# Two fp32 chunks of a layer's matmul in three fp32r passes each, with their parts made on ScalarE and VectorE

## The diff under test

For all groups from the third on (62 of 64) the first two fp32 chunks are multiplied in three fp32r passes. ScalarE copies each product to fp32r (`high`), and VectorE subtracts the copy from the product (`low`). The weights' parts are made once at the start. The slots of the first three chunks move: from 14, 21 and 28 of the period's 32 to 19, 26 and 29; the copies stand at slots 8 and 15, the subtractions at 10 and 17.

```diff
+PASSES = 2
 def layer1_slots():
...
         elif n == 2:
             places, far, relu = [-9, -6, -3, 2, 4], (-8, -5), (6, 7, 9)
+            split = [(-19, -17), (-15, -14)]
         else:
-            places, far, relu = [-18, -11, -4, 2, 4], (-8, -5), (6, 7, 9)
+            places, far, relu = [-13, -6, -3, 2, 4], (-8, -5), (6, 7, 9)
+            split = [(-24, -22), (-17, -15)]
...
+        for i, (hi, lo) in enumerate(split):
+            z_hi[start + hi], z_lo[start + lo] = (n, i), (n, i)
...
+            def high(g, i):
+                act.wait_ge(z_ready, (g - 2) * FULL + i + 1)
+                if g > 2:
+                    act.wait_ge(chunk_done, (g - 1) * CHUNKS + i + 1)
+                act.activation(z_hi[:, i, :], chunk(g % 2, SPLIT[i]), ACT.Copy).then_inc(z_hi_ready, 1)
...
                     if at in P_HI_AT:
                         relu_high(P_HI_AT[at])
+                    if at in Z_HI_AT:
+                        high(*Z_HI_AT[at])
...
+            def low(g, i):
+                dve.wait_ge(z_hi_ready, (g - 2) * PASSES + i + 1)
+                dve.tensor_tensor(z_lo[:, i, :], chunk(g % 2, SPLIT[i]), z_hi[:, i, :].bitcast(F32), ALU.subtract)\
+                    .then_inc(z_lo_ready, 1)
...
+                    if at in Z_LO_AT:
+                        low(*Z_LO_AT[at])
...
                     i = SPLIT.index(k)
-                    if g > 1:
-                        pe.wait_ge(z_ready, (g - 2) * FULL + i + 1)
+                    if g > 1 and i < PASSES:
+                        pe.wait_ge(z_lo_ready, (g - 2) * PASSES + i + 1)
+                        pe.matmul(c_ps[:, :], w0_hi[:, i, :], z_hi[:, i, :], start=(k == 0), stop=False)
+                        pe.matmul(c_ps[:, :], w0_hi[:, i, :], z_lo[:, i, :], start=False, stop=False)
+                        last = pe.matmul(c_ps[:, :], w0_lo[:, i, :], z_hi[:, i, :], start=False, stop=False)
                     else:
...
```

More of the change, by code:

```diff
@@ L64, in layer1_slots @@
 def layer1_slots():
-    chunks, far_hi, far_lo, p_hi, p_lo, sum1 = {}, {}, {}, {}, {}, {}
+    chunks, far_hi, far_lo, p_hi, p_lo, sum1, z_hi, z_lo = {}, {}, {}, {}, {}, {}, {}, {}
     for n in range(1, GROUPS):
@@ L69, in layer1_slots @@
         if n == 1:
-            places, far, relu = [4, 6, 8, 10, 11], (6, 8), (13, 13, 14)
+            places, far, relu, split = [4, 6, 8, 10, 11], (6, 8), (13, 13, 14), []
         elif n == 2:
             places, far, relu = [-9, -6, -3, 2, 4], (-8, -5), (6, 7, 9)
+            split = [(-19, -17), (-15, -14)]
         else:
-            places, far, relu = [-18, -11, -4, 2, 4], (-8, -5), (6, 7, 9)
+            places, far, relu = [-13, -6, -3, 2, 4], (-8, -5), (6, 7, 9)
+            split = [(-24, -22), (-17, -15)]
         chunks.update((start + s, (n, k)) for k, s in enumerate(places))
@@ L77, in layer1_slots @@
             table[start + s] = n
-    return chunks, far_hi, far_lo, p_hi, p_lo, sum1
-CHUNKS_AT, FAR_HI_AT, FAR_LO_AT, P_HI_AT, P_LO_AT, SUM1_AT = layer1_slots()
+        for i, (hi, lo) in enumerate(split):
+            z_hi[start + hi], z_lo[start + lo] = (n, i), (n, i)
+    return chunks, far_hi, far_lo, p_hi, p_lo, sum1, z_hi, z_lo
+CHUNKS_AT, FAR_HI_AT, FAR_LO_AT, P_HI_AT, P_LO_AT, SUM1_AT, Z_HI_AT, Z_LO_AT = layer1_slots()
 XE_SLOT, T_SLOT, XT_SLOT = 13, 16, 18
@@ L127, in dlrm_tower @@
         z = sb("z", [P, 2, FULL, COLS])
+        z_hi = sb("z_hi", [P, PASSES, COLS], F32R)
+        z_lo = sb("z_lo", [P, PASSES, COLS], F32R)
+        w0_hi = sb("w0_hi", [P, PASSES, N1], F32R)
+        w0_lo = sb("w0_lo", [P, PASSES, N1], F32R)
         z_far = sb("z_far", [P, 2, COLS])
@@ L214, in dlrm_tower @@
         z_ready = sem("z_ready")
+        z_hi_ready = sem("z_hi_ready")
+        z_lo_ready = sem("z_lo_ready")
+        w0_hi_ready = sem("w0_hi_ready")
+        w0_lo_ready = sem("w0_lo_ready")
         z_far_ready = sem("z_far_ready")
@@ L481, in _ @@
             act.wait_ge(w0_summed, 1)
+            act.activation(w0_hi[:, :, :], w0_sum[:, 0:PASSES, :], ACT.Copy).then_inc(w0_hi_ready, 1)
             act.activation(w0_far_part[:, :, :], w0_sum[:, FULL:FULL + 2, :], ACT.Copy).then_inc(w0_far_hi_ready, 1)
@@ L648, in _ @@
             dve.tensor_tensor(w0_sum[:, :, :], w0_sb[:, 0, :, :], w0_sb[:, 1, :, :], ALU.add).then_inc(w0_summed, 1)
+            dve.wait_ge(w0_hi_ready, 1)
+            dve.tensor_tensor(w0_lo[:, :, :], w0_sum[:, 0:PASSES, :], w0_hi[:, :, :].bitcast(F32), ALU.subtract)\
+                .then_inc(w0_lo_ready, 1)
             dve.wait_ge(w0_far_hi_ready, 1)
@@ L727, in multiply_chunk @@
                     i = SPLIT.index(k)
-                    if g > 1:
-                        pe.wait_ge(z_ready, (g - 2) * FULL + i + 1)
-                    else:
-                        pe.wait_ge(first_z, g * FULL + i + 1)
-                    last = pe.matmul(c_ps[:, :], w0_sum[:, ORDER[k], :], chunk(g % 2, k),
-                                     start=(k == 0), stop=(k == CHUNKS - 1))
+                    if g > 1 and i < PASSES:
[3 more added lines that the diff above has]
+                        last = pe.matmul(c_ps[:, :], w0_lo[:, i, :], z_hi[:, i, :], start=False, stop=False)
+                    else:
+                        if g > 1:
+                            pe.wait_ge(z_ready, (g - 2) * FULL + i + 1)
+                        else:
+                            pe.wait_ge(first_z, g * FULL + i + 1)
+                        last = pe.matmul(c_ps[:, :], w0_sum[:, ORDER[k], :], chunk(g % 2, k),
+                                         start=(k == 0), stop=(k == CHUNKS - 1))
                 last.then_inc(chunk_done, 1)
@@ L823, in _ @@
             pe.wait_ge(w0_summed, 1)
+            pe.wait_ge(w0_lo_ready, 1)
             pe.wait_ge(w0_far_ready, 1)
```

## The computation

```python
e = stack([tbl_f[ids[:, f]] for f in range(32)], axis=1)   # 1024 x 32 x 32
x0, prev, outs = e, e, []
for W in (filter_0, filter_1):                             # each layer has 128 outputs
    z = einsum('bhd,bmd->bhmd', x0, prev).reshape(b, h * m, d)
    cur = relu(einsum('bpd,pn->bnd', z, W[0]))
    prev = cur
    outs.append(cur)
z = sum(concatenate(outs, axis=1), axis=-1)
h = maximum(concatenate([z, dense_ctx], axis=1) @ W_top1 + b_top1, 0.0)
h = maximum(h @ W_top2 + b_top2, 0.0)
y = h @ W_top3
```

## Where the time went without the edit

| what | before |
|---|---|
| time, median of 3 runs | 1741.91 us (1741.18 to 1742.21) |
| the profiled execution: its own time, its span | 1742.77 us, 1740.9 us |
| busy of the span: TensorE, VectorE, ScalarE, GpSimd | 97%, 85%, 85%, 80% |
| idle of ScalarE and VectorE between 800 and 1000 us | 23.2 us, 24.1 us |
| fp32 chunks of layer 1 (L732), instructions, busy | 512 records for 256 chunks, 260.6 us |
| granted TensorE clock | 1.00 |

### Profiler output for the unedited kernel

How to read it: one execution, slowest core, us unless ns; L and a number is a source line. 1 busy time by engine, 2 the same in 40 slices (tenths; PEclk the granted TensorE clock), 3 DMA queues, 4 the chain that set the end, 5 groups by cost and what they waited for, 6 DMA issues and landing times.

```text
span 1740.9 us, 27145 instructions
## 1 busy us (share of the span) xinstructions
PE 1687.5 (97%) x6935; PEld 1291.5 (74%) x6935; DVE 1483.1 (85%) x3966; ACT 1482.7 (85%) x5364; POOL 1386.4 (80%) x1149
## 2 busy tenths in 40 slices
PE   0899999999999999999999999999999999999998
PEld 0677777777777777777777777777777777777776
DVE  2688898888888888888889889888889888888895
ACT  2688888888888898888888898888888888888895
POOL 7789888888888888888888888888888886667650
PEclk9999999999999999999999999999999999999999
DMA  4312122122212212212212221221221221221100
GB/s 108 104 62 83 47 78 82 60 65 82 72 53 82 80 45 81 82 46 79 82 53 71 82 67 58 82 76 49 82 82 45 79 82 48 71 79 59 60 1 1
DMA packets 86943, 117.56 MB, mean 68 GB/s; under 512 B 14801, under 2 KB 37073, under 8 KB 86786
## 3 DMA queue, kind: packets, MB, share of 16 engines
q1 hardware_dynamic: 78594, 111.62, 19.9%
q0 software_dynamic: 8192, 4.21, 1.4%
HBM read 107.52 MB, written 8.26 MB: 67 GB/s over the span
## 4 chain that ended last, share of the span: by engine, by line
PE 92%; DVE 3%; POOL 2%; issue 2%; ACT 1%; DMA 0%; DVEq 0%; ACTq 0%
PE g_ps L748 26%; PE g_ps L749 26%; PE g_ps L747 26%; PE c_ps L732 12%; POOL emb L333 2%; DVE run L569 2%; DVE run L577 1%; PE c_ps L725 1%; ACT scaled L439 1%; PE xt_ps L717 0%; ACT g_ps L448 0%; PE g_ps L821 0%; PE g_ps L786 0%; PE g_ps L788 0%; PE g_ps L787 0%
## 5 line engine op out<-in xcount | busy, mean ns | idle before, releaser
L439 ACT ACTIVATE scaled<-g_ps,emb 128x128 f32<-128x128 f32 x3072 | 893.3, 421 | 38.5 <-PE g_ps L749 37.9
L747 PE MATMUL g_ps<-w_hi,p_hi 128*128 128x512 f32 x2048 | 907.3, 443 | 3.6 <-DVE run L577 1.9
L749 PE MATMUL g_ps<-w_hi,p_lo 128*128 128x512 f32 x2048 | 802.2, 392 | 0.0
L748 PE MATMUL g_ps<-w_lo,p_hi 128*128 128x512 f32 x2048 | 801.5, 391 | 0.0
L448 ACT ACTIVATE g_ps<-g_ps,emb 128x128 f32<-128x128 f32 x2048 | 593.4, 389 | 158.1 <-PE g_ps L749 158.1
L569 DVE SCALAR_TENSOR_TENSOR run<-g_ps,emb,run 128x128 f32<-128x128 f32 x2048 | 575.9, 343 | 56.5 <-PE g_ps L749 22.2
L347 POOL TENSOR_TENSOR scaled<-scaled 128x512 f32<-128x512 f32 x256 | 332.6, 1299 | 224.7 <-ACT scaled L439 208.8
L747 PEld LDWEIGHTS g_ps<-w_hi,p_hi 128*128 128x128 f32 x2048 | 384.7, 188 | 147.8 <-issue 58.5
L748 PEld LDWEIGHTS g_ps<-w_lo,p_hi 128*128 128x128 f32 x2048 | 384.9, 188 | 132.7 <-issue 60.6
L577 DVE TENSOR_TENSOR run<-g_ps,run 128x512 f32<-128x512 f32 x512 | 352.5, 689 | 139.6 <-ACT g_ps L448 119.0
L749 PEld LDWEIGHTS g_ps<-w_hi,p_lo 128*128 128x128 f32 x2048 | 384.3, 188 | 83.2
(11 more groups left out here) (110 smaller groups left out, 426.2 us busy)
## 6 DMA issues: line engine op xcount, KB each, us to landing
z<-x_rows SPq DMA_DIRECT2D x252, 256.0 KB, 4.3
x_here<-x_rows SPq DMA_DIRECT2D x63, 256.0 KB, 2.9
z_far<-x_rows SPq DMA_DIRECT2D x63, 256.0 KB, 4.6
x_rows<-xt SPq DMA_DIRECT2D x126, 64.0 KB
emb<-tbl,ids_sb POOLq DMA_INDIRECT x256, 2.8
z<-W_top SPq DMA_DIRECT2D x2, 512.0 KB, 4.9
z<-w_a SPq DMA_DIRECT2D x1, 384.0 KB, 3.8
z<-w_b SPq DMA_DIRECT2D x1, 384.0 KB, 4.4
```

Of the source, the lines that this page charges most:

```text
L439: last = act.activation(scaled[:, step % SCALED_BUFS, (at * HPB + j) * N2:(at * HPB + j + 1) * N2], ring(step, slot)[:, j * N2:(j + 1) * N ...
L747: pe.matmul(to, hi, w_hi, start=True, stop=False)
L748: pe.matmul(to, hi, w_lo, start=False, stop=False)
L749: pe.matmul(to, lo, w_hi, start=False, stop=True).then_inc(ready, 1)
```

## Timing with the edit

New time over old: 1.0476, so slower.

The changed kernel takes 1825.0 us (1823.9 to 1825.48, 4 runs) where the kernel before takes 1742.06 us: 1.0476 times as long, 95% interval 1.0463 to 1.0489, or 83 us more. The profiled execution took 1825.48 us, its span is 1823.5 us. The granted clock is 1.0 in both.

The account below looks back on a forecast made before the run. The prediction took TensorE to bound the kernel's steady part: 1741.9 us, less 22 us saved by three passes, plus 15 us of waits, gave about 1735 us, with a range of 1719 to 1748 us.

Parts of the forecast that it names:

- about 0.6 us each: Per split chunk, one 128x512 ACTIVATE on ScalarE and one subtraction on VectorE, 1.2 us per engine and group.
- the wait of 0.25 us a group: Bank of 853.99: first new subtraction delays its accumulation's end to about 853.35; 62 x 0.25 = 15 us.
- Three passes save 22 us on TensorE: TensorE, 124 chunks: three passes cost 0.68 us against 0.86 us for an fp32 chunk, saving 22 us.
- The moved slots cost nothing by themselves: Without the chunk at 851.72 TensorE reaches the bank of 853.99 about 0.87 us earlier; no separate cost was summed.
- ScalarE's copies might add their delay: Copies before the scaling of the same banks raise the wait to 0.5 us a group, 31 us: 1751 us; slower got 0.18.
- The later chunks give the lag back: After the wait at the bank of 853.99, later chunks in the group recover the lag with no further wait.
- the margin of one bank in one group: Bank of 853.99 needs an accumulation ending at 852.88; the margin of 1.1 us turns into a wait.

## Review

### Why the prediction was wrong

The forecast was 1735 us (1719 to 1748), faster; the kernel takes 1825 us, 83 us slower than before. The main cause, shown by the runs: the two subtractions a group that VectorE has to make read both operands from SBUF, and nearly every one (116 of 124) waits until the GpSimd instruction that is under way is over. One takes 1.445 us on average. With one operand in PSUM, at the same place and of the same size, it takes 0.678 us and the kernel 1746.9 us. With the subtractions left out the kernel takes 1728.8 us. The operand's place alone is worth 78 of the 83 us.

The failed step is the size of the subtraction, "about 0.6 us each", and with it the wait of 0.25 us a group that was worked out from it; the forecast does not mention GpSimd at all. VectorE's time for the 124 of them is 179 us and not 74 us (124 x 0.6); with one operand in PSUM it is 84 us. In the kernel before, VectorE had about 3 us a group to spare (24.1 us idle in 200), and two contended subtractions take 2.9 us.

Point by point:

- *Three passes save 22 us on TensorE.* A split chunk does take 0.68 us (passes started at 902.70, 902.92 and 903.15 us, the next bank at 903.38), as forecast. The kernel with only the slots moved takes 1750.8 us, and the one with the same slots, the three passes and the copies but no subtractions takes 1728.8 us, 22 us less. The fp32 chunk was put slightly too low: from its start at 851.72, over the bank behind it, to the next bank at 853.28 are 1.56 us, and a bank takes 0.68 us, so the chunk costs 0.88 us and not 0.86, which is between 2 and 3 us over 124 chunks.
- *The moved slots cost nothing by themselves.* Missed by 8 us: with only the slots moved the kernel takes 1750.8 us against 1742.5 us. The forecast looked at the margin of one bank in one group. With the slots moved TensorE comes earlier behind slot 14 since the chunk is gone, and once in every eight groups that is too early for the transpose, which waits 0.42 us for ScalarE, and once for the bank of slot 18, which waits 0.42 us for VectorE. With the rest this is 1.0 us in each of eight tiles.
- *A wait opens in front of slot 16, about 0.25 us a group, 15 us.* The place is right, and for uncontended subtractions so is the price: they add 18 us (1728.8 to 1746.9 us), with 0.27 us more (0.34 against 0.08) between the transpose and the bank of slot 16 behind it. In the changed kernel that distance is 1.05 us, 0.97 us more a group than without the subtractions.
- *ScalarE's copies might add their delay.* They do not make the loss: with the copies kept and only the subtractions gone the kernel is faster than before.
- *The later chunks give the lag back.* Not with contended subtractions: VectorE is busy for 187 of 200 us, the second one of a group takes up to 1.70 us, and TensorE loses another 0.38 us a group on average in front of slots 23 to 25 and 0.18 us in front of slot 3.

The sum as measured, each term the difference of two kernels: 1742.5 + 8.3 (the slots moved) - 22.0 (three passes, with ScalarE's copies) + 18.1 (subtractions at 0.68 us) + 78.1 (their second operand in SBUF, and so the turns with GpSimd) = 1825.0 us.

It could have been read from the kernel before. VectorE's sum over two SBUF operands (L598) has a mean of 941 ns there, and the like one over a PSUM bank (L553), same size, takes 675 ns:

```profile
L598 DVE SCALAR_TENSOR_TENSOR sum<-run,sum 128x512 f32<-128x512 f32 x56 | 52.7, 941 | 0.0
L553 DVE SCALAR_TENSOR_TENSOR sum<-c_ps,sum 128x512 f32<-128x512 f32 x56 | 37.8, 675 | 0.0
```

One of the first kind in the timeline, VectorE and then GpSimd:

```profile
866.52 1.01 DVE L598 SCALAR_TENSOR_TENSOR sum<-run,sum 128x512 f32<-128x512 f32 x1
```

```profile
865.67 1.30 POOL L341 TENSOR_TENSOR scaled<-scaled 128x512 f32<-128x512 f32 x1
```

It ends at 867.53, 0.56 us after GpSimd's instruction ends at 866.97. GpSimd is busy for 85% of the steady part, so a new instruction of this kind was likely to meet it. The forecast names no row for its 0.6 us; the two VectorE instructions of this size beside its place, of 0.67 and 0.69 us, each read one operand from a PSUM bank.

### What to carry to other kernels

Before pricing a VectorE instruction with two tensor operands, ask where both lie: if both are in SBUF and GpSimd is busy most of the time, add the rest of a GpSimd instruction to it (here 0.77 us on average to 0.68 us), and take its price from a row with the same kinds of operands. Making the instruction shorter does not take that wait away (with 64 of the 512 columns it still took 0.71 us on average, and the kernel 1768.0 us); one operand in PSUM does, and so should a place in VectorE's order that falls into an idle stretch of GpSimd, which was not tried. A new VectorE instruction in front of the emptying of a bank that TensorE needs about 1 us later turns into a wait once it uses that margin up: here 0.27 us a group when the instruction took 0.68 us, and 0.97 us when it took 1.47 us.

### What the runs showed of the hardware

- A 128x512 fp32 subtraction on VectorE from PSUM and SBUF took 669 to 686 ns in all 124 cases with GpSimd at work, and one from two SBUF operands 673 to 1737 ns, median 1562 ns.
- With 64 columns and two SBUF operands it took 205 ns at the least and 1148 ns at the most. What was left of it after GpSimd's instruction ended was 0.08 or 0.09 us, and 0.55 us with 512 columns.
- GpSimd waits as well: its product behind the second subtraction took 1.71 us on average, against 1.29 us. Its gather (L347) took 1.27 us (median) in 48 cases in which it began while a new subtraction ran, and 0.99 us in the 144 others between 200 and 1600 us.
- ScalarE's copy between two SBUF tiles took 763 or 764 ns with the full subtractions, with the narrow ones, and with none.
